# Weight transfers of a mixture-of-experts stage issued from ScalarE's queue instead of SyncE's

### Which function is being tuned?

```python
probs = jax.nn.softmax(logits, axis=-1)
topv, topi = jax.lax.top_k(probs, NUM_SELECTED)
gate = jnp.sum(jax.nn.one_hot(topi, NUM_BANKS, dtype=tensor.dtype) * topv[..., None], axis=-2)
h = jax.nn.relu(jnp.einsum('bsd,edh->bseh', tensor, W1) + b1)
y = jnp.einsum('bseh,ehm->bsem', h, W2) + b2
out = jnp.einsum('bse,bsem->bsm', gate, y)
```

### Which lines change?

SyncE no longer issues the weights of the following expert. ScalarE issues them, on its own queue, behind the copy of the expert's last tile to `ysb`; its loop over the experts is split so that the last four issue none. The copy has waited for the last product of that tile. The bytes, the ring and the semaphores are the same.

```diff
-            def expert(e, u, following):
+            def expert(e):
                 first, end = tiles_of(sp, e)
                 with sp.Fori(first, end) as j:
...
                     sp.wait_ge(y_ready, j + 1)
                     sp.dma_start(slot_rows[bass.ds(j * P, P), :], ysb[:, :]).then_inc(y_out, 16)
-                if following is not None:
-                    sp.dma_start(wexp[:, u, :], experts[bass.ds(following, 1)].rearrange("o p c -> (o p) c")
-                                 ).then_inc(w_in[u], 16)
                 return end
...
+            def expert(e, u, following):
+                b1 = wexp[:, u, WCOLS - HB:WCOLS]
+                first, end = tiles_of(act, e)
+                with act.Fori(first, end) as j:
+                    act.wait_ge(up_a, j + 1)
+                    for i in range(4):
+                        r = nc.scalar.activation(hid[:, i, :], up_bank_a[:, i * P:(i + 1) * P], ACT.Relu,
+                                                 bias=b1[:, i:i + 1])
+                    r.then_inc(relu_a, 1)
+                    act.wait_ge(down, j + 1)
+                    act.wait_ge(y_out, j * 16 + 16)
+                    nc.scalar.activation(ysb[:, :], y_bank[:, 0:D], ACT.Copy).then_inc(y_ready, 1)
+                if following is not None:
+                    act.dma_start(wexp[:, u, :], experts[bass.ds(following, 1)].rearrange("o p c -> (o p) c")
+                                  ).then_inc(w_in[u], 16)
+            with act.Fori(0, EXPERTS // RING - 1) as g:
                 for u in range(RING):
-                    b1 = wexp[:, u, WCOLS - HB:WCOLS]
...
+                    expert(g * RING + u, u, g * RING + (RING + u))
+            for u in range(RING):
+                expert(EXPERTS - RING + u, u, None)
```

More of the change, by code:

```diff
@@ L384, in _ @@
                 for u in range(RING):
-                    expert(g * RING + u, u, g * RING + (RING + u))
+                    expert(g * RING + u)
             for u in range(RING):
-                end = expert(EXPERTS - RING + u, u, None)
+                end = expert(EXPERTS - RING + u)
             sp.wait_ge(xs_in, end * 16 + 16)
@@ L997, in _ @@
             act.wait_ge(slots_ready, 2)
-            with act.Fori(0, EXPERTS // RING) as g:
-                for u in range(RING):
-                    b1 = wexp[:, u, WCOLS - HB:WCOLS]
[L1001 to L1010, removed]
+            def expert(e, u, following):
[14 more added lines that the diff above has]
+            with act.Fori(0, EXPERTS // RING - 1) as g:
+                for u in range(RING):
+                    expert(g * RING + u, u, g * RING + (RING + u))
+            for u in range(RING):
+                expert(EXPERTS - RING + u, u, None)
         @block.vector
```

### What does the profiler show before the change?

How to read it: one execution, slowest core, us unless ns; L and a number is a source line. 1 busy time by engine, 2 the same in 40 slices (tenths; PEclk the granted TensorE clock), 3 DMA queues, 4 the chain that set the end, 5 groups by cost and what they waited for, 6 DMA issues and landing times.

```text
span 384.4 us, 5979 instructions
## 1 busy us (share of the span) xinstructions
PE 336.3 (87%) x1929; PEld 272.6 (71%) x1930; DVE 141.9 (37%) x332; ACT 114.9 (30%) x309; POOL 59.0 (15%) x67
## 2 busy tenths in 40 slices
PE   4999799999999999999965399999999999999700
PEld 3767577666666677777743299889999999889600
DVE  0203967888837752534163012211311211121122
ACT  1014076687751341433240012112112212211100
POOL 0000214344450020320017000000000000000062
PEclk9999998899999999999965589999999999999965
DMA  7992000000079900000003108887347847841133
GB/s 264 388 422 102 0 0 3 1 2 0 3 284 414 329 2 0 0 2 0 0 3 109 45 21 289 337 326 287 120 167 276 308 181 257 313 183 41 41 98 92
DMA packets 17196, 54.85 MB, mean 143 GB/s; under 512 B 1900, under 2 KB 12762, under 8 KB 14874
## 3 DMA queue, kind: packets, MB, share of 16 engines
q1 hardware_dynamic: 16218, 52.20, 36.8%
q0 software_dynamic: 960, 2.43, 2.1%
HBM read 46.77 MB, written 7.85 MB: 142 GB/s over the span
## 4 chain that ended last, share of the span: by engine, by line
PE 72%; DMA 10%; DVE 6%; POOL 5%; issue 4%; ACT 1%; SPq 0%; POOLq 0%; ACTq 0%; DVEq 0%
PE bank L484 21%; PE bank L850 16%; PE bank L863 14%; DMA xs<-slot_rows 6%; PE bank L598 4%; PE bank L636 3%; DVE rstd L1040 3%; PE bank L527 2%; PE bank L622 2%; POOL spec L450 2%; PE bank L714 2%; POOL slot_rows L439 2%; PE bank L595 2%; PE bank L827 1%; DMA spec<-in_spec_c 1%
## 5 line engine op out<-in xcount | busy, mean ns | idle before, releaser
L850 PEld LDWEIGHTS bank<-late,wexp 128*128 128x128 f32 x608 | 73.4, 198 | 4.3 <-issue 3.5
L850 PE MATMUL bank<-late,wexp 128*128 x608 | 74.1, 282 | 2.1 <-issue 2.0
L863 PE MATMUL bank<-wexp,keym 128*128 128x256 f32 x304 | 68.7, 379 | 0.0
L1304 DVE TENSOR_SCALAR keym<-bank,wexp 128x128 f32<-128x128 f32 x76 | 21.4, 344 | 114.9 <-PE bank L850 114.9
L863 PEld LDWEIGHTS bank<-wexp,keym 128*128 128x128 f32 x304 | 56.3, 190 | 6.9
L1005 ACT ACTIVATE keym<-bank,wexp 128x128 f32<-128x128 f32 x76 | 21.7, 368 | 48.2 <-PE bank L850 48.2
L450 POOL DMA_INDIRECT spec<-slot_rows,slot x10 | 9.5, 947 | 156.2 <-POOLq L446 153.5
L1010 ACT ACTIVATE ysb<-bank 128x256 f32<-128x256 f32 x19 | 7.3, 384 | 86.8 <-PE bank L863 86.8
L414 POOL TENSOR_TENSOR patchm<-patchm,rden 111x444 f32<-111x444 f32 (+1 forms) x24 | 20.3, 844 | 25.2 <-DVE rden L1124 25.1
L598 PE MATMUL bank<-wexp,cen 128*111 128x444 f32 (+1 forms) x48 | 20.9, 517 | 0.0
L1040 DVE RECIPROCAL rstd<-std 128x296 f32<-128x296 f32 x8 | 16.0, 2000 | 8.2 <-ACT std L884 8.2
(11 more groups left out here) (164 smaller groups left out, 451.4 us busy)
## 6 DMA issues: line engine op xcount, KB each, us to landing
wexp<-in_experts SPq DMA_DIRECT2D x16, 2052.0 KB, 9.0
slot_rows<-ysb SPq DMA_DIRECT2D x1, 3456.0 KB, 27.5
xs<-slot_rows SPq DMA_DIRECT2D x21, 128.0 KB, 5.8
slot_rows<-ysb SPq DMA_DIRECT2D x19, 128.0 KB, 2.3
patchm<-in_patches SPq DMA_DIRECT2D x2, 888.0 KB, 9.5
late<-in_inproj_w SPq DMA_DIRECT2D x1, 1024.0 KB
late<-in_conv_w SPq DMA_DIRECT2D x1, 1024.0 KB
spec<-in_spec_c SPq DMA_DIRECT2D x3, 256.0 KB, 5.3
```

The lines of the kernel that those rows point to most:

```text
L850: mm = nc.tensor.matmul(up_bank[:, i * P:(i + 1) * P], w1[:, k, m * P:(m + 1) * P], xsT[:, bass.ds(j, 1), k, :].rearrange("p j n -> p (j n)"),
L863: mm = nc.tensor.matmul(y_bank[:, 0:D], hid[:, m, :], w2[:, m, :], start=m == 0, stop=m == HB - 1)
L1304: r = nc.vector.tensor_scalar(hid[:, 4 + i, :], up_bank_b[:, i * P:(i + 1) * P], b1[:, 4 + i:5 + i], 0.0, ALU.add, ALU.max)
```

### What were the times without the change?

| | |
|---|---|
| median of 3 runs | 384.36 us (380.93 to 386.75) |
| profiled execution | 386.5 us, span 384.4 us, granted clock 0.93 |
| TensorE busy | 336.3 us (87%) |
| ScalarE busy | 114.9 us (30%) |
| transfers of the hardware queue | 52.20 MB, 36.8% of the 16 DMA engines' time |
| expert loop, first to last product on TensorE | 218.53 to 362.8 us |

### Faster or slower?

The kernel now needs 3.9% more time.

The changed kernel takes 399.8 us against 384.1 us before, a ratio of 1.039 (95% interval 1.034 to 1.045). The forecast was 383 us with a range of 378.5 to 387.5.

A forecast was written before the change was run, and what follows sets the result against it. The prediction took TensorE's matrix work, 7.25 us a tile, to bound the expert loop. From 384.4 us it took off about 1.5 us of stall on loads of rows, giving near 383 us, with a range of 378.5 to 387.5.

The forecast's parts named there:

- TensorE sets the pace at 7.25 us a tile: Expert loop: a tile without a stall takes TensorE 0.22 + 3.46 + 3.57 = 7.25 us, back to back.
- Loads of rows, no longer in the queue behind weights: Expert loop: TensorE's three waits for rows, 1.6 us in all, are what the change can remove.
- The issue costs ScalarE 0.33 us and fits into its 1.32 us of idle time: ScalarE between copy and next ReLU: twelve added weight issues fit, if each costs the 0.33 us it takes on SyncE.
- Nothing waits for them: Weights in the expert loop: they start up to a microsecond earlier, but are loaded four experts ahead, so nothing waits.
- The prediction's strongest way to a slower kernel: Expert loop: weights compete with row loads, most take 8 to 9 us, some 398 us; slower by over 2%: 0.09.

### Why was the prediction wrong?

The main cause, shown: the store of each tile's result, 128 KB, has to share the DMA engines with 2 MB of weights that are now issued beside it, from another queue, instead of behind it on the same queue. It lands after 8.4 us instead of 2.3. There is one result buffer, so the next copy waits for that store, and the copy, the issue and the landing make a ring of 9.4 us in a loop whose matrix work takes 7.25 us a tile. TensorE waits 13.2 us, and the expert loop grows from 144.3 to 157.7 us. With the weights cut into pieces of 2,052 bytes and nothing else changed, the store lands after 4.4 us, and the kernel takes 381.5 us, 0.998 times the kernel before (0.991 to 1.005). The same cut in the kernel before leaves its loop at 144.3 us.

The sum had four steps.

1. TensorE sets the pace at 7.25 us a tile. Right of the kernel before, and again once the store gets through.

2. Loads of rows, no longer in the queue behind weights, give back the 1.6 us that TensorE waits for them in the loop. The mechanism was right, and it is too small to see in the time. TensorE's wait for rows inside the loop fell from 1.6 to 0.6 us in the changed kernel. With pieces of 2,052 bytes it was nothing when ScalarE issues the weights and 2.7 us when SyncE does, and the two loops differ by about as much, 141.6 against 144.3 us.

3. The issue costs ScalarE 0.33 us and fits into its 1.32 us of idle time. Right in what it meant for TensorE: the issue took 0.34 us, and when each tile had a result buffer of its own TensorE did not wait for the ReLU at all, with the twelve issues still there. But the 1.32 us were not all free, since ScalarE loads the loop's bounds in them: in that run it was mostly 1.58 us from copy to ReLU behind an issue, against 1.31 us without one. The room is not large. With the store issued there too, TensorE waited 6.8 us.

4. "Nothing waits for them": the weights may start up to a microsecond earlier and it matters to no one. This step failed. It asked who waits for the weights, and not what the weights had been waiting behind. In the kernel before, SyncE issued the store, and the weights 0.7 us after it on the same queue. That order kept the store clear of those weights. It could still stand behind the weights of the expert before: one issued at 236.80 us took 3.2 us and landed 0.6 us after weights that had been issued at 230.29. The change took the order away: the weights are issued as soon as the copy is done, in one tile of the trace 0.28 us ahead of the store. The store itself does not appear in the prediction, though ScalarE waits for it by name in the lines that the change moves (`act.wait_ge(y_out, j * 16 + 16)`).

The price could have been read from the timeline of the kernel before:

```profile
259.61 0.35 SPq L377 DMA_DIRECT2D slot_rows<-ysb  x1
260.32 0.33 SPq L379 DMA_DIRECT2D wexp<-in_experts  x1
...
266.30 0.38 ACT L1010 ACTIVATE ysb<-bank 128x256 f32<-128x256 f32 x1 [4.40 <-PE bank L863]
```

From the issue of a store to the next copy are 266.30 - 259.61 = 6.7 us. A store that lands within that is free: the one of 6.4 us, with rows in two pieces, cost nothing that can be measured. One that lands with the weights, which took 9.0 us, is about 2.3 us late, twelve times at most.

The prediction's strongest way to a slower kernel had nearly the measured time, 398 us, but by luck, with the wrong transfer in it: it had the loads of rows slowed to 8 to 9 us by the weights. They took 5.4 us in the median and 8.3 at most, against 5.8 and 8.6 before. The same sharing hit the store, which is issued together with the weights and has the one buffer behind it.

That transfers from different queues share the same engines is what the Trainium skill, "DMA: Bandwidth & Descriptors", section "Issuing engines are not separate DMA queues", states; the 8.4 us of the store agree. Its section "Queues, rings and completion order" says that each DMA engine takes turns between the queues it has work for, a whole packet at a time. The runs agree in direction: at the same 2 MB the store took 8.4, 6.4 and 4.4 us as the weights' rows came in one, two and eight pieces. How many rows make a packet there no run here shows; in the trace of the changed kernel the two transfers moved about row by row, once the store had begun (below).

Of the loop's 13.4 us, the waits for the ReLU are 13.2; the waits for rows are 1.0 us less than before; one group of products at a lower clock adds 1.7 us (below), and the first tile's products took 1.3 us less (5.39 against 6.68 us). These come to 12.6 us, and 0.8 us is not assigned.

### What carries over to other kernels?

Before a transfer is moved to another queue, list what it was issued behind: on one queue the small transfer that was issued first stayed ahead of the large one here, and a second queue gave that up. (The change moved the weights to another queue and also ahead of the store in time, by 0.28 us instead of 0.7 us behind it. No run here has whole rows issued from the other queue well after the store, so how much of the loss the lead alone would save is open.) For each such small transfer, read from the trace the time from its issue to the next use of its buffer; that is what it may take, and beside a large transfer it can take as long as the large one. If the large one must be on its own queue, cutting its rows into smaller pieces let the small one through here, and a result buffer for each tile gave back most of the loop's loss (10.1 of 13.4 us) but not all.

### What did the runs show of the hardware that was not expected?

A transfer of 128 KB in rows of 1 KB, issued within 0.3 us of one of 2 MB in rows of 16,416 bytes on another queue, took as long as the large one (8.4 against 8.6 us), though it is a sixteenth of its size. Equal shares by bytes would have let it out far sooner. The packets of the trace show what happened instead, counted by queue for the weights and the store issued at 256.21 and 256.49 us (packets, MB, share of the engines; q10 is ScalarE's queue, q1 SyncE's). First from 256.4 to 260.4 us, then from 260.4 to 263.7 us:

```profile
q10 hardware_dynamic: 61, 1.00, 82.6%
```

```profile
q10 hardware_dynamic: 66, 1.07, 79.4%
q1 hardware_dynamic: 63, 0.06, 5.5%
```

For 4 us only the weights moved, about half of their 128 rows. Then one row of the store moved for about each row of the weights, though the one has 1,024 bytes and the other 16,416. The other 65 of the store's 128 rows moved only as the weights came to their end. The other eleven pairs look alike.

One stall of TensorE cost more than itself. The windows of the changed kernel (stretch and its length in us, busy time and instructions of PE, PEld, DVE, ACT and POOL, granted clock, DMA share, GB/s):

```profile
254.00:259.50 5.50, 2.02 (x17) 1.59 (x15) 1.54 (x5) 1.50 (x5) 0.00 (x0) 1.00 0.47 129
259.50:265.00 5.50, 5.43 (x18) 4.48 (x19) 0.00 (x0) 0.02 (x1) 0.00 (x0) 0.69 0.78 307
265.00:275.00 10.00, 10.00 (x77) 9.59 (x77) 1.46 (x5) 2.36 (x8) 0.00 (x0) 1.00 0.68 236
```

After 5.5 us in which it was busy for 2.02 us, the granted clock of the next 5.5 us was 0.69, between its two levels of 1.2 and 2.4 GHz, and the sixteen products there took 5.41 us instead of 3.72 us at full clock. The other stalls of the loop, of 0.9 to 2.2 us, did not have this: the products after them took 3.72 us. It happened again with a buffer for each tile, after the one wait of 4.7 us for rows (0.63 from 259.2 to 265 us; the products took 5.41 us).
